# Dense attention: scores made once and kept in SBUF, with the maxima as a running elementwise maximum

### Which function is being tuned?

```python
s = jax.nn.sigmoid(x @ Ws)
vals, idx = jax.lax.top_k(s, TOPK)
...
scores = jnp.zeros_like(s).at[bi, ti, idx].set(vals)
q = (x @ Wq).reshape(b, t, H, DH).transpose(0, 2, 1, 3)
...
attn = jax.nn.softmax(jnp.einsum('bhid,bhjd->bhij', q * scale, k), axis=-1)
out = jnp.einsum('bhij,bhjd->bhid', attn, v)
proj = jnp.einsum('bhtd,hde->bhte', out, Wo) + bo[None, :, None, :]
return jnp.einsum('bhte,bth->bte', proj, scores)
```

### Which lines change?

The scores of a unit are made once, with the keys on the partitions. ScalarE copies each unit from PSUM to `P`, whose ring grows from 8 to 16 slots, and VectorE keeps running elementwise maxima in `run`, one for the even and one for the odd units: the first two units of a quad are only copied, the third and fourth are compared with those copies, and the others with the running maximum. ScalarE copies a unit from the third on after its maximum is taken. At the end of a quad VectorE joins the two running maxima and their halves to `top` (128 x 512), TensorE turns `top` into `lift`, now in PSUM, VectorE reduces it to `neg`, and TensorE spreads `neg` over the partitions into the same `lift`. The shift reads `P` and `lift` and writes `P` in place. The score slots in PSUM go from three to two. Each engine takes two units of a kind in a row.

```diff
-    QUADS, UNITS, AHEAD, NEXT, RING, SLOTS = 2 * CPB, 8, 12, 2, 8, 3
-    N = QUADS * UNITS
+    QUADS, UNITS, AHEAD, NEXT, RING, SLOTS = 2 * CPB, 8, 12, 2, 16, 2
+    N, PER_MAX = QUADS * UNITS, UNITS - 2
     with Scope(nc, "da") as sc:
         q, k = sc.sb("q", [128, 2, S]), sc.sb("k", [128, 2, S])
         v = sc.sb("v", [128, 2, ST, DH3])
         P = sc.sb("P", [128, RING, 2, CH])
-        mx, neg = sc.sb("mx", [128, 2, 4, 2]), sc.sb("neg", [128, 2, 4])
-        lift = sc.sb("lift", [128, 2, CH])
+        run, top = sc.sb("run", [128, 2, 2, CH]), sc.sb("top", [128, 2, CH])
+        neg = sc.sb("neg", [128, 2, 4])
         ones_f = sc.sb("ones_f", [128, 2])
         psum, zs = sc.sb("psum", [128, 2, CH]), sc.sb("zs", [128, 2, CH])
...
-        s_ps = sc.ps("s_ps", [128, SLOTS, 2, CH])
+        s_ps, lift = sc.ps("s_ps", [128, SLOTS, 2, CH]), sc.ps("lift", [128, 2, CH])
...
-        def units(last):
-            every = [[("max", g + AHEAD), ("exp", g + NEXT), ("exp", g + NEXT + 1), ("max", g + AHEAD + 1)] for g in range(0, N, 2)]
-            return [[u for u in step if u[1] < N or not last] for step in every]
-
...
+        def maxima_through(it, g):
+
+            return quad_of(it, g) * PER_MAX + max(g % UNITS - 1, 0)
 
...
+            emit(0, range(-AHEAD, N, 2), N * NH3)
             with eng.Fori(1, NH3 - 1) as it:
-                emit(it, False, False)
-            emit(NH3 - 1, False, True)
-
-        def before(it, quad):
-            return (it, quad - 1) if quad else (it - 1, QUADS - 1)
+                emit(it, range(0, N, 2), N * NH3)
+            emit(NH3 - 1, range(0, N, 2), N)
+
+        def scored_in(g, limit):
+            return [x for x in (g + AHEAD, g + AHEAD + 1) if x < limit]
+
+        def exped_in(g, limit):
+            return [x for x in (g + NEXT, g + NEXT + 1) if 0 <= x < limit]
 
...
+                def score(it, g):
+                    p, quad, u = place(g)
+                    if g % (N // 2) == 0:
+                        pe.wait_ge(loaded[p], (it + g // N + 1) * (16 * N_DMA))
+                    reach(pe, copied, unit(it, g - SLOTS + 1))
                     for c in range(2):
-                        if kind == "max":
-                            tile, part = (quad % CPB) * 4 + g % UNITS // 2, 2 * (g % 2) + c
-                            mm = pe.matmul(s_ps[:, slot, c, :], q[half(c), p, tile * 128:(tile + 1) * 128],
-                                           k[half(c), p, part * CH:(part + 1) * CH], start=True, stop=True)
-                        else:
-                            kt = 2 * (g % UNITS) + c
-                            mm = pe.matmul(s_ps[:, slot, c, :], k[half(c), p, kt * 128:(kt + 1) * 128],
-                                           q[half(c), p, (quad % CPB) * CH:(quad % CPB + 1) * CH], start=True, stop=True)
+                        kt = 2 * u + c
+                        mm = pe.matmul(s_ps[:, g % SLOTS, c, :], k[half(c), p, kt * 128:(kt + 1) * 128],
+                                       q[half(c), p, (quad % CPB) * CH:(quad % CPB + 1) * CH], start=True, stop=True)
                     mm.then_inc(scored, 1)
 
...
+                def turn(it, g):
+                    n = quad_of(it, g)
+                    pe.wait_ge(joined, n + 1)
+                    reach(pe, shifted, (n - 1) * UNITS)
                     for t in range(4):
-                        mm = pe.transpose(x_ps[:, t * 128:(t + 1) * 128], neg[:, quad % 2, t:t + 1].to_broadcast([128, 128]), ident)
+                        at = slice(t * 128, (t + 1) * 128)
+                        mm = pe.transpose(lift[:, g // UNITS % 2, at], top[:, g // UNITS % 2, at], ident)
+                    mm.then_inc(turned, 1)
+
+                def spread_maxima(it, g):
+                    pe.wait_ge(neg_ready, quad_of(it, g) + 1)
+                    for t in range(4):
+                        mm = pe.transpose(lift[:, g // UNITS % 2, t * 128:(t + 1) * 128],
+                                          neg[:, g // UNITS % 2, t:t + 1].to_broadcast([128, 128]), ident)
                     mm.then_inc(spread, 1)
 
...
+                def emit(it, steps, limit):
+                    for g in steps:
+                        u = g % UNITS
+                        first = isinstance(it, int) and it == 0
+                        if u == 4 and g >= -4 and g - 2 + AHEAD < limit:
+                            turn(it, g - 4 + UNITS)
+                        for x in scored_in(g, limit):
+                            score(it, x)
+                        if g >= 0:
+                            weigh(it, g)
+                            weigh(it, g + 1)
+                        if u == 0 and (g > 0 or not first and g == 0):
+                            z_sums(it, g - UNITS)
+                        if u == 2 and (g > 2 or not first and g == 2):
+                            project(it, g - 2 - UNITS)
+                        if u == 4 and g >= -4 and g - 2 + AHEAD < limit:
+                            spread_maxima(it, g - 4 + UNITS)
+
+                pe.wait_ge(cleared, 1)
                 heads(pe, emit)
+                z_sums(NH3 - 1, N - UNITS)
+                project(NH3 - 1, N - UNITS)
 
...
+                def keep(it, g):
+                    if g % UNITS < 2:
+                        act.wait_ge(scored, unit(it, g + 1))
+                    else:
+                        act.wait_ge(maxed, maxima_through(it, g))
+                    reach(act, weighed, unit(it, g - RING + 1))
+                    reach(act, pooled, unit(it, g - RING + 1))
+                    act.activation(P[:, g % RING, :, :], s_ps[:, g % SLOTS, :, :], ACT.Copy).then_inc(copied, 1)
+
+                def exp(it, g):
+                    act.wait_ge(shifted, unit(it, g + 1))
                     act.activation(P[:, g % RING, :, :], P[:, g % RING, :, :], ACT.Exp).then_inc(exped, 1)
 
...
+                def emit(it, steps, limit):
+                    for g in steps:
+                        first = isinstance(it, int) and it == 0
+                        for x in scored_in(g, limit):
+                            keep(it, x)
+                        if g % UNITS == 0 and (g > 0 or not first and g == 0):
+                            copy_o(it, g - UNITS)
+                        for x in exped_in(g, limit):
+                            exp(it, x)
+
...
-                def maxima(it, g, made, slot):
-                    dve.wait_ge(scored, made)
-                    dve.tensor_reduce(mx[:, g // UNITS % 2, g % UNITS // 2, g % 2:g % 2 + 1], s_ps[:, slot, :, :].rearrange("p c n -> p (c n)"),
-                                      AX.X, ALU.max, negate=True).then_inc(taken, 1)
-
-                def join(it, quad, made):
-                    wait(dve, taken, made, alone)
-                    if not (isinstance(it, int) and it * QUADS + quad < 2):
-                        dve.wait_ge(spread, it * QUADS + (quad - 1))
-                    dve.tensor_reduce(neg[:, quad % 2, :], mx[:, quad % 2, :, :], AX.X, ALU.min).then_inc(neg_ready, 1)
-
...
+                def maxima(it, g):
+
+                    u = g % UNITS
+                    if u < 2:
+                        return
+                    dve.wait_ge(scored, unit(it, g + 1))
+                    if u < 4:
+                        wait(dve, copied, unit(it, g - 1))
+                        other = P[:, (g - 2) % RING, :, :]
+                    else:
+                        wait(dve, maxed, quad_of(it, g) * PER_MAX + (u - 3))
+                        other = run[:, u % 2, :, :]
+                    dve.tensor_tensor(run[:, u % 2, :, :], s_ps[:, g % SLOTS, :, :], other, ALU.max).then_inc(maxed, 1)
+
+                def join(it, g):
+                    n = quad_of(it, g)
+                    wait(dve, maxed, n * PER_MAX + PER_MAX)
+                    steps_done(dve.tensor_tensor(run[:, 0, :, :], run[:, 0, :, :], run[:, 1, :, :], ALU.max))
+                    reach(dve, turned, n - 1)
+                    dve.tensor_tensor(top[:, g // UNITS % 2, :], run[:, 0, 0, :], run[:, 0, 1, :], ALU.max).then_inc(joined, 1)
+
+                def negate(it, g):
+                    n = quad_of(it, g)
+                    dve.wait_ge(turned, n + 1)
+                    reach(dve, spread, n - 1)
+                    dve.tensor_reduce(neg[:, g // UNITS % 2, :], lift[:, g // UNITS % 2, :].rearrange("p (t k) -> p t k", t=4),
+                                      AX.X, ALU.max, negate=True).then_inc(neg_ready, 1)
+
+                def shift(it, g):
                     if g % UNITS == 0:
-                        dve.wait_ge(lifted, it * QUADS + (quad + 1))
-                    if not (isinstance(it, int) and it * N + g < RING):
-                        dve.wait_ge(weighed, it * N + (g - RING + 1))
-                        dve.wait_ge(pooled, it * N + (g - RING + 1))
-                    dve.tensor_tensor(P[:, g % RING, :, :], s_ps[:, slot, :, :], lift[:, quad % 2, :].unsqueeze(1).to_broadcast([128, 2, CH]),
```

(179 more changed lines are left out.)

38 lines of the change are left out of this document (13 added, 25 removed).

### Where does the old version spend its time?

One profiled execution on the slowest core, in us unless ns is written; L12 is line 12 of the kernel. 1 busy time (PEld: TensorE's weight loads), 2 busy tenths in 40 slices (PEclk: granted clock), 3 DMA queues, 4 the chain that ended last, 5 costly groups with the idle time before them and its releaser, 6 DMA issues. The chain is left out here.

```text
span 6843.4 us, 83076 instructions
## 1 busy us (share of the span) xinstructions
PE 5162.8 (75%) x23563; PEld 1824.3 (27%) x23563; DVE 5173.7 (76%) x6576; ACT 4130.7 (60%) x5995; POOL 1828.8 (27%) x1241
## 2 busy tenths in 40 slices
PE   4799987698468687333334687878758999999999
PEld 2233333233122122000001122222214444444443
DVE  5799994444756563898995799999964888888887
ACT  3566663434534356898995799999961333333333
POOL 0277761000200000000000000000002777777776
PEclk7899999799678899555556899999987999999999
DMA  0000000000131211000001332332221101110110
GB/s 19 27 1 0 0 0 18 16 0 0 61 74 39 44 40 22 12 0 4 0 0 64 44 43 38 42 44 38 39 40 31 31 16 32 32 32 16 32 32 13
DMA packets 205439, 177.21 MB, mean 26 GB/s; under 512 B 145522, under 2 KB 186750, under 8 KB 196830
## 3 DMA queue, kind: packets, MB, share of 16 engines
q1 hardware_dynamic: 205038, 172.33, 12.9%
HBM read 121.05 MB, written 51.23 MB: 25 GB/s over the span
## 5 line engine op out<-in xcount | busy, mean ns | idle before, releaser
L2183 DVE TENSOR_REDUCE cs_neg<-cs_s_ps 128x1 f32<-128x1024 f32 x1024 | 1185.3, 1215 | 79.1 <-PE cs_s_ps L2047 60.1
L2101 ACT ACTIVATE cs_E<-cs_s_ps,cs_neg 128x1024 f32<-128x1024 f32 x1024 | 1137.3, 1116 | 82.0 <-DVE cs_neg L2183 66.2
L2456 ACT ACTIVATE da_P<-da_P 128x1024 f32<-128x1024 f32 x512 | 541.3, 1057 | 930.9 <-DVE da_P L2531 912.0
L2497 POOL TENSOR_TENSOR da_psum<-da_psum,da_P 128x1024 f32<-128x1024 f32 x384 | 905.6, 2358 | 366.8 <-ACT da_P L2456 333.4
L2514 DVE TENSOR_REDUCE da_mx<-da_s_ps 128x1 f32<-128x1024 f32 x512 | 623.9, 1220 | 198.7 <-PE da_s_ps L2380 198.6
L1474 PE MATMUL hypb_o_ps<-hypb_P,hypb_vq 128*32 128x512 f32 (+3 forms) x640 | 194.5, 932 | 607.2 <-DVEq L1865 403.3
L2047 PE MATMUL cs_s_ps<-cs_q,cs_k 64*128 64x512 bf16 x2048 | 401.3, 396 | 274.7 <-ACT cs_E L2101 233.4
L2531 DVE TENSOR_TENSOR da_P<-da_s_ps,da_lift 128x1024 f32<-128x1024 f32 x512 | 600.6, 1215 | 3.5 <-PE da_s_ps L2384 3.4
L2380 PE MATMUL da_s_ps<-da_k,da_q 64*128 64x512 f32 x2048 | 553.1, 618 | 21.3 <-DMA da_v<-vf 15.7
L2058 PE MATMUL cs_r_ps<-cs_E,cs_w 128*32 128x512 f32 x4096 | 550.7, 612 | 2.4 <-POOL cs_w L2143 0.9
L673 POOL TENSOR_TENSOR scan_hC<-scan_h,scan_c_sb 128x512 f32<-128x512 f32 x256 | 401.2, 1587 | 496.7 <-DVE scan_h L710 496.7
(11 more groups left out here) (444 smaller groups left out, 9296.6 us busy)
## 6 DMA issues: line engine op xcount, KB each, us to landing
da_q<-qf SPq DMA_DIRECT2D x32, 512.0 KB, 9.3
da_k<-kf SPq DMA_DIRECT2D x32, 512.0 KB, 10.4
cs_q<-q_parts SPq DMA_DIRECT2D x384, 32.0 KB
cs_k<-k_parts SPq DMA_DIRECT2D x384, 32.0 KB
qf<-cs_side_sb SPq DMA_DIRECT2D x32, 256.0 KB, 3.4
kf<-cs_side_sb SPq DMA_DIRECT2D x32, 256.0 KB, 4.5
vf<-cs_side_sb SPq DMA_DIRECT2D x32, 256.0 KB, 5.3
da_v<-vf SPq DMA_DIRECT2D x16, 512.0 KB, 11.3
```

What stands on the lines that cost most here:

```text
L2101: act.activation(E[:, seg.slot(t, E_RING), h, :], s_ps[:, seg.slot(u, RING, 2), :], ACT.Exp, bias=neg[:, g, j, h:h + 1], accum_out=z[:, g, ...
L2183: dve.tensor_reduce(neg[:, g, j, h:h + 1], s_ps[:, seg.slot(u, RING, 2), :], AX.X, ALU.max, negate=True).then_inc(maxed, 1)
L2456: act.activation(P[:, g % RING, :, :], P[:, g % RING, :, :], ACT.Exp).then_inc(exped, 1)
L2497: pool.tensor_tensor(psum[:, :, :], psum[:, :, :], P[:, g % RING, :, :], ALU.add).then_inc(pooled, 1)
```

### How fast was the old version?

| | before |
|---|---|
| median of 3 runs | 6832.75 us (6825.24 to 6846.84) |
| the profiled execution's span | 6843.4 us |
| TensorE busy | 5162.8 us (75%) |
| VectorE busy | 5173.7 us (76%) |
| ScalarE busy | 4130.7 us (60%) |
| GpSimd busy | 1828.8 us (27%) |
| first to last shift of the dense attention (start times) | 5253.0 to 6819.4 us |

### Faster or slower?

Change in run time: +3.0%.

The changed kernel took 7038.73 us (median of four, 7034.84 to 7043.20) against 6829.80 us for the kernel before: ratio 1.0298, 95% interval 1.0283 to 1.0313. It is slower by 209 us, where 133 us less had been forecast, and lies outside the range.

A forecast was written before the change was run, and what follows sets the result against it. VectorE was to bound dense attention: 19.9 us of work plus waits of 0.8 and 1.5 us, 22.3 us a group; 64 x 2.2 = 141 us saved, less some 8, gives 6700 us, range 6630 to 6790.

The forecast's parts named there:

- 133 us less: Whole kernel: 64 groups saving 2.2 us each, 141 us, less some 8 us for the first units, from 6833 us.
- VectorE at 19.9 us: Dense attention, each group of 512 queries: VectorE becomes the limit, still sixteen passes, 19.9 us of work.
- 2.3 us of waits: Each group: about 0.8 us for dependent VectorE steps, about 1.5 us for scores behind the spread and two slots.
- ScalarE's 18 us: Each group: eight added copies of 128x1024 at 1.06 us take ScalarE from 9.4 to about 18 us.
- The way to slower: TensorE granted clock 0.74: its 16.7 us become 22.6, a group 25 us, the kernel 6873 us; slower had chance 0.08.
- 22.3 us a group: Dense attention, each of 64 groups: VectorE's work plus waits, 22.3 us where a group took 24.5 us.
- The rival that fell: Follow-up forecast on the early output copy: two score slots set the pace, kernel stays above 6990 us; no chance given.

### Why was the prediction wrong?

**The main cause.** The change makes TensorE stand still for some 4.0 us in nearly every group of 512 queries, and then, in most, run at little more than half its clock for 8.4 us. ScalarE copies a finished output bank from PSUM to SBUF only behind two exponentials and, new with the change, the copies of the next two units of scores: 5.2 us after the last matmul into the bank, where in the kernel before it was 0.12 us. TensorE cannot start the new group without the bank, and has the next scores queued behind. The clock granted in the 8.4 us behind the gap was 0.65 and 0.55. Such a group takes 27.32 us, before it was 24.66. With four extra matmuls put into the gap, and the output copy left as late as it was, the clock there was 1.00, the group took 24.33 us and the kernel 6884 instead of 7039 us: 154 us are the clock alone. With the output copy one step earlier the gap went and the kernel took 6876 us.

**The rest of the loss went with the loop.** ScalarE stands still for some 7 us at the first score copy of each of the five turns of the loop over the heads, now right in front of the copy that TensorE waits for. With the gap filled and the loop written out as well, the kernel took 6818 us, 67 us less than with the loop. The five standstills are some 35 us of that (a group there took 31.2 to 31.6 us instead of 24.33); the rest was spread over other groups, for a reason that no trace names. Clock and loop, 154 + 67 = 221 us, are the loss of 209 us and a gain of some 12 us that the change then keeps. The Trainium skill says, in "Runtime: NRT & Kernel Launch", section "Instruction fetch mechanics", that a taken branch whose target isn't among the instructions at hand stalls the engine until they are fetched; the run without the loop agrees with it, but no run here shows that a fetch is what ScalarE waits for.

**The step that failed.** The prediction summed the engines' work in a group rightly: it had VectorE at 19.9 us, and the trace has 567 of 800 us, 19.4 us of the mean 27.4 us of a group. It then added 2.3 us of waits, for dependent VectorE steps and for scores behind the two slots, with no rows named for either, and left out the one that counted: the wait of TensorE for the output copy (3.97 us), whose place in ScalarE's order could be read from the diff, and with it the clock behind that wait (3.0 us of a group). ScalarE's 18 us had been held harmless because they are fewer than VectorE's 20; an engine with spare time over a group still delays what stands behind other work in its order, here by 5.2 us.

**The clock was seen, but as a tail.** The way to slower that the prediction named, less clock for a TensorE that is no longer full, is the one that came; it got a chance of 0.08, and 25 us a group. It was read from the mean clock of another stage (0.74 at 61% busy). The mean of a stage was the wrong thing to read: in the changed stage TensorE is busy 77% of the time, the clock stands at 1.00 for most of a group, and the slow stretch lies behind one idle piece of 4 us, on matmuls that the next maxima wait for: VectorE stood idle 6.21 us there, and 3.55 us with the gap filled.

**Where the forecast gain went after that.** The forecast was 22.3 us a group. With the output copy one step earlier and the gap gone it was 24.43 us. The last join of the running maxima, both operands in SBUF, then met GpSimd's sums for the softmax: 2.71 us instead of 0.69, TensorE waiting 3.96 us behind it, and half clock again. With GpSimd's sums cut to a few columns the join took 0.69 us and a group 20.74 us. So the forecast's work of VectorE fits into 22.3 us, with neither the gap nor that collision; but that run leaves out most of the sums, so it is no kernel to use. The Trainium skill states the rule, in "SBUF — State Buffer", section "Who interferes with whom": "A DVE instruction with two SBUF inputs contends with a GpSimd instruction that reads SBUF". The traces agree: the shifts, with one operand in PSUM, take 1.21 us beside the same sums, and maxima moved to two SBUF operands took 2.15 to 2.54 us instead of 1.22.

**The rival that fell.** That the chain score, maximum, copy through two slots sets the pace is not the cause: with slots and chain untouched, the filled gap and the earlier copy both brought the group to 24.3 to 24.4 us, and the earlier copy with GpSimd's sums cut brought it to 20.74 us. A run that shortened the chain by taking the maxima from SBUF ran into the collision (7442 us) and doesn't count for or against.

**What stays open.** Early copy, full sums, a join without two SBUF operands and the loop written out were not tried together; so what the change would be worth with all three costs gone is not measured.

### What carries over to other kernels?

When a change takes work from the engine that was full, go through each in-order engine at the points where a group ends, and ask what stands ahead of the instruction that frees a shared bank; put such a copy ahead of work that can come later. Look at the single gaps of TensorE beside its mean load: here a gap of 4 us cost 3 us more by slow matmuls behind it, and dummy matmuls in the gap are a quick test of whether the clock is the cost. An elementwise step with both operands in SBUF is priced with what GpSimd does at that moment, and moving it in time can change that price.

### What did the runs show of the hardware?

- A TensorE gap of 3.97 us was followed by 8.4 us granted 0.65 and 0.55 of the clock, with transfers running or not; after one of 3.88 us only the weighing was slow (3.55 us); gaps of 1.74 and 1.90 us were followed by matmuls at full speed (1.94 and 1.16 us).
- A 128x512 maximum with both operands in SBUF took 0.69 us alone and 2.71 us beside a GpSimd sum, and that GpSimd sum, which also met the 128x1024 join before, 3.11 instead of 2.36 us: each holds up the other.
- ScalarE's standstill at a turn of the loop is 6.1 to 7.6 us. The kernel before has the same loop and hardly felt it (25.4 to 25.9 us for the group there, 24.66 for the others); ScalarE was idle for over half of the time there, which may be why, but no run shows it.
